# A graph-attention block with a ternary feed-forward: smaller key blocks, tables set and read tile by tile, and a pairs' stage with three pairs in work

## The diff under test

- A key block holds 8 chunks instead of 16, in two buffers used in turn, so a block is fetched while the one before is compared; the comparisons run on into the values' stage.
- The two first weight slabs are loaded ahead of the tables. Each table has its own semaphore; two are set before the keys are fetched, three after. A scatter waits for its own table alone.
- The sums of the first node tile's layer norm go from VectorE to ScalarE, and the first slab's matmuls need only its high half at first.
- SyncE, not GpSimd, issues the reads of the tables, one node tile at a time; a tile is merged just ahead of its first score.
- A turn of the pairs' stage projects pair i, scores pair i - 1 and finishes pair i - 2; q2 has two buffers. The low half of a pair's output goes to GpSimd (the last two stay on VectorE), both heads in one operation. There are 10 turns instead of 9.
- The additions of `bo` go into turns 3 to 5 of GpSimd; `hidden_scale` and the thresholds come earlier. Of the 64 magnitude sums, stage one has 27 (18 before), the values 12 (14) and the pairs 25 (32).

```diff
-CPI = 16
+CPI = 8
+BLOCKS = -(-CH // CPI)
...
+CELL_BLOCKS = (0, 4, *range(CPI, CH, CPI))
...
+G_STAGE1, G_VALUES, G_PAIRS = (2, 4, 4, 4, 4, 3, 3, 3), (2, 1, 2, 1, 2, 1, 2, 1), (4, 3, 3, 3, 3, 3, 3, 3)
...
+LAG = 1
+TURNS = PAIRS + LAG + 1
...
+            sp.dma_start(raw[:, 0], w_slabs[0]).then_inc(raw_in[0], 16)
             sp.dma_start(cols_i[:], edge_cols).then_inc(edges_in, 16)
             sp.dma_start(bias[:], biases).then_inc(const_in, 16)
+            sp.dma_start(raw[:, 1], w_slabs[1]).then_inc(raw_in[1], 16)
...
-            sp.dma_start(raw[:, 0], w_slabs[0]).then_inc(raw_in[0], 16)
+            def set_table(t):
+                sp.dma_start(tables[t].rearrange("(n p m) o -> p n (m o)", n=NT, p=P),
+                             (zeros if t else first_table)[:]).then_inc(tables_set[t], 16)
+            def fetch_keys(b):
+                n = min(CPI, CH - b * CPI)
+                wait(sp, keys_used, b - 1)
+                sp.dma_start(key_bc[b % 2][:, 0:n * P],
+                             key_dram[b * CPI * P:(b * CPI + n) * P].partition_broadcast(P)).then_inc(key_in[b % 2], 16)
+            sp.wait_ge(first_made, NT + 1)
+            for t in range(2):
+                set_table(t)
             sp.wait_ge(key_out, 16)
-            sp.dma_start(key_bc[:, 0:CPI * P],
-                         key_dram[0:CPI * P].partition_broadcast(P)).then_inc(key_in, 16)
-            for j in range(1, 3):
-                sp.dma_start(raw[:, j], w_slabs[j]).then_inc(raw_in[j], 16)
-            sp.wait_ge(first_made, NT + 1)
-            sp.dma_start(tables[0].rearrange("(n p m) o -> p n (m o)", n=NT, p=P), first_table[:]).then_inc(tables_set, 16)
-            for t in range(1, TABLES):
-                sp.dma_start(tables[t].rearrange("(n p m) o -> p n (m o)", n=NT, p=P), zeros[:]).then_inc(tables_set, 16)
+            fetch_keys(0)
+            sp.dma_start(raw[:, 2], w_slabs[2]).then_inc(raw_in[2], 16)
+            for t in range(2, TABLES):
+                set_table(t)
+            fetch_keys(1)
             sp.dma_start(b1c[:], b1).then_inc(const_in, 16)
-            def fetch_keys(b):
-                n = min(CPI, CH - b * CPI)
-                sp.wait_ge(keys_used, b)
-                sp.dma_start(key_bc[:, 0:n * P],
...
+                if i == 3:
+                    sp.wait_ge(pool_lo, 1)
+                    sp.dma_start(bor, bo.partition_broadcast(P)).then_inc(bo_in, 16)
                 for j in range(2):
                     fetch_pair(i, j)
-                    for _ in range(G_PAIRS // 2):
-                        fetch_gamma(next(gammas))
+                    if i <= PAIRS:
+                        for _ in range((G_PAIRS[i - 1] + 1 - j) // 2):
+                            fetch_gamma(next(gammas))
+                if i == 1:
+                    sp.wait_ge(slab_done, STAGE1)
+                    for n in range(NT):
+                        for t in (TABLES - 1, *range(TABLES - 1)):
+                            sp.wait_ge(scattered[t], 16 * len(range(t, CH, TABLES)))
+                            sp.dma_start((mask_n, *table_sb)[t][:, n],
+                                         tables[t][n * P * N:(n + 1) * P * N].rearrange("(p m) o -> p (m o)", p=P)
+                                         ).then_inc(table_in[n], 16)
...
-            pool.wait_ge(tables_set, 16 * TABLES)
             for c in range(CH):
                 t, n = c % TABLES, c // TABLES
                 if c in CELL_BLOCKS:
                     pool.wait_ge(cells_made, CELL_BLOCKS.index(c) + 1)
                 if n:
                     pool.wait_ge(scattered[t], 16 * n)
+                else:
+                    pool.wait_ge(tables_set[t], 16)
                 g.indirect_dma_start(out=tables[t], out_offset=bass.IndirectOffsetOnAxis(ap=cell[:, c:c + 1], axis=0),
                                      in_=value[:, c:c + 1], in_offset=None, bounds_check=N * N - 1,
                                      oob_is_err=False).then_inc(scattered[t], 16)
-            for t, dest in enumerate((mask_n, *table_sb)):
-                pool.wait_ge(scattered[t], 16 * len(range(t, CH, TABLES)))
-                g.dma_start(dest[:], tables[t].rearrange("(n p m) o -> p n (m o)", n=NT, p=P)).then_inc(table_in[t], 16)
-            pool.wait_ge(b1_max, 1)
-            g.partition_all_reduce(hs[:, 1:2], hs[:, 0:1], P, bass.bass_isa.ReduceOp.max).then_inc(b1_all, 1)
...
+            def pv_low(f):
+                pool.wait_ge(pv_hi, f + 1)
+                g.tensor_tensor(hT_lo[:, f], pv_whole[:], hT_hi[:, f].bitcast(F32), ALU.subtract).then_inc(pv_lo, 1)
+            for i in range(1, PAIRS):
+                split_slot(2, KO + 4 + i, STAGE2 + 2 * i + 1)
+                if i > LAG:
+                    pv_low(i - LAG - 1)
+                split_slot(0, KO + 5 + i, STAGE2 + 2 * i + 2)
+                if i == 3:
+                    pool.wait_ge(b1_max, 1)
+                    g.partition_all_reduce(hs[:, 1:2], hs[:, 0:1], P, bass.bass_isa.ReduceOp.max).then_inc(b1_all, 1)
+                if i >= BO_FROM and i < BO_FROM + NT:
+                    pool.wait_ge(bo_in, 16)
+                    pool.wait_ge(h_made, 2 * NT)
+                    g.tensor_tensor(xs[:, i - BO_FROM], xs[:, i - BO_FROM], bor, ALU.add).then_inc(bo_added, 1)
...
-            pool.wait_ge(bo_in, 16)
-            pool.wait_ge(h_made, 2 * NT)
-            for n in range(NT):
-                g.tensor_tensor(xs[:, n], xs[:, n], bor[:], ALU.add).then_inc(bo_added, 1)
...
-            split(1)
+            a.activation(ew_s[:, 3], ew_s[:, 0], ACT.Exp, scale=-1.0)
             for ko in range(KO):
+                if ko == KO // 2:
+                    split(1)
...
+                def gamma(k):
+                    if i < PAIRS and k < G_PAIRS[i]:
+                        magnitudes()
+                turn(f, 2)
+                turn(f, 3)
+                gamma(0)
+                if i == PAIRS:
+                    split_out(3)
+                if i == TURNS - 1:
+                    split_out(6)
+                exp(p, 0)
+                exp(p, 1)
+                turn(f, 4)
+                turn(f, 5)
+                if i == PAIRS:
+                    split_out(4)
+                if i == TURNS - 1:
+                    split_out(7)
+                    eng.wait_ge(gsum_all, 2)
+                    signs(0, 0, 0)
+                gamma(3)
+                exp(p, 2)
+                exp(p, 3)
+                if i == PAIRS:
+                    split_out(5)
+                project_out(i, 0)
+                if i == 0:
+                    split_pair(0)
+                pv_move(f, 0)
+                pv_move(f, 1)
+                turn(p, 0)
+                turn(p, 1)
+                gamma(1)
+                pv_out(f)
+                exp(p, 4)
+                exp(p, 5)
+                gamma(2)
+                project_out(i, 1)
+                if i == 0:
+                    split_pair(1)
+            for i in range(TURNS):
+                stage2(i)
...
+            dve.wait_ge(w_lo_made, 1)
+            split(1)
+            split(2)
             compare(0, range(0, 4))
-            dve.wait_ge(w_lo_made, 2)
-            split(2)
             compare(0, range(4, CPI))
             for s in range(1, STAGE1):
                 low_q(s - 1)
                 split(s + 2)
-                if s >= 3:
-                    compare(s // 3, COMPARED[s % 3])
+                if s == 1:
+                    compare(1, COMPARED[0])
+                compare(s // 3 + 1, COMPARED[s % 3])
...
+                p, f = i - LAG, i - LAG - 1
+                turn(f, 2)
+                turn(f, 3)
+                norm(f, 4)
+                norm(f, 5)
+                if i == TURNS - 1:
+                    thresholds()
+                mask_scores(p, 0)
+                mask_scores(p, 1)
+                turn(f, 4)
+                turn(f, 5)
                 if i == PAIRS:
                     sum_magnitudes()
+                mask_scores(p, 2)
+                mask_scores(p, 3)
+                norm(p, 0)
+                norm(p, 1)
+                project_out(i, 0)
+                if i == 0:
+                    split_pair(0)
+                pv_sum(f, 0)
+                pv_sum(f, 1)
                 if i == PAIRS:
                     dve.wait_ge(w_hi_made, STAGE2 + 4 + 3)
                     v.tensor_tensor(wo_lo[:, 2], raw[:, WO_IN_SLOT[2]], wo_hi[:, 2].bitcast(F32),
                                     ALU.subtract).then_inc(wo_lo_made[2], 1)
+                turn(p, 0)
+                turn(p, 1)
+                mask_scores(p, 4)
+                mask_scores(p, 5)
+                if f >= PAIRS - 2:
+                    pv_low(f)
+                norm(p, 2)
+                norm(p, 3)
+                project_out(i, 1)
+                if i == 0:
+                    split_pair(1)
+            for i in range(TURNS):
+                stage2(i)
                 if i == PAIRS:
...
```

(159 more changed lines are left out.)

405 lines of the change are left out of this document (109 added, 296 removed).

## What the kernel has to compute

```python
h = layernorm(x)
q, k, v = h @ wq.T + bq, h @ wk.T + bk, h @ wv.T + bv
q2, k2, v2 = q @ wiq.T + biq, k @ wik.T + bik, v @ wiv.T + biv      # split into 16 heads
mask = full((N, N), -inf)
mask = mask.at[src, dst].set(softplus(edge_type_weights)[edge_type - 1])  # the last edge of a cell wins
# an empty diagonal cell gets the weight of the last type
attn = softmax(einsum('hnd,hmd->hnm', q2, k2) / 8 + mask)
x = x + (heads of attn @ v2) @ wo.T + bo
Wq1, Wq2 = ternary(W1), ternary(W2)     # clip(round(W / (mean(abs(W)) + eps)), -1, 1)
x = x + relu(layernorm(x) @ Wq1.T + b1) @ Wq2.T + b2
```

## Baseline

| | before |
|---|---|
| median of 3 runs | 555.85 us (552.81 to 556.32) |
| the profiled execution's own time | 556.06 us |
| its span | 554.0 us |
| TensorE (PE) busy | 481.0 us, 87% of the span |
| VectorE (DVE) busy | 347.5 us, 63% |
| ScalarE (ACT) busy | 320.7 us, 58% |
| GpSimd (POOL) busy | 212.4 us, 38% |
| share of the chain that ended last: PE, DMA, DVE | 37%, 18%, 18% |
| granted TensorE clock, mean | 0.966 of full speed |

### Its profile

The page is one execution under the profiler, slowest core; times in us unless marked ns, Lnnn a source line. Parts: engine busy times, 40 slices in busy tenths (PEclk is TensorE's granted clock), DMA queues, the critical chain, the costliest instruction groups (busy, mean ns, idle before and its releaser), DMA issues.

```text
span 554.0 us, 8037 instructions
## 1 busy us (share of the span) xinstructions
PE 481.0 (87%) x2610; PEld 370.3 (67%) x2610; DVE 347.5 (63%) x751; ACT 320.7 (58%) x548; POOL 212.4 (38%) x175
## 2 busy tenths in 40 slices
PE   0699978798999478889889989968999999999992
PEld 1699978798888366777678768856555555555550
DVE  5576655555324677777777876897556556556552
ACT  5245454337676356778777865315756756756740
POOL 4767777777776133424243343731000000000001
PEclk9799989988999969999999999989999999999997
DMA  6976576756999906353645437111755665656713
GB/s 222 350 250 241 216 289 265 299 197 248 340 382 322 396 18 228 123 190 146 227 142 194 159 117 264 51 64 59 240 196 188 219 200 188 221 194 192 221 41 114
DMA packets 35796, 113.75 MB, mean 205 GB/s; under 512 B 7030, under 2 KB 9404, under 8 KB 35004
## 3 DMA queue, kind: packets, MB, share of 16 engines
q1 hardware_dynamic: 31884, 110.46, 56.1%
q0 software_dynamic: 3888, 3.01, 1.8%
HBM read 108.82 MB, written 4.62 MB: 205 GB/s over the span
## 4 chain that ended last, share of the span: by engine, by line
PE 37%; DMA 18%; DVE 18%; issue 9%; POOL 7%; ACT 7%; SPq 2%; POOLq 0%; DVEq 0%
PE bank L1188 15%; PE bank L1222 15%; DMA mask_table<-value,cell 14%; POOL mask_table L395 7%; DVE probs L818 4%; DVE pT_lo L825 3%; DVE probs L809 2%; DMA table_sb<-mask_table 2%; DMA mask_table<-zeros 2%; PE bank L1012 2%; ACT probs L539 2%; PE bank L1014 2%; PE bank L1013 2%; DVE pv_whole L835 1%; DVE hT_lo L844 1%
## 5 line engine op out<-in xcount | busy, mean ns | idle before, releaser
L395 POOL DMA_INDIRECT mask_table<-value,cell x99 | 111.8, 1129 | 37.4 <-issue 23.5
L924 DVE SCALAR_TENSOR_TENSOR tern<-stream,thr,sgn 128x1024 f16<-128x1024 f32 x64 | 83.6, 1347 | 20.6 <-PE bank L1222 20.4
L488 ACT ACTIVATE stream<-stream 128x1024 f32<-128x1024 f32 x64 | 67.5, 1056 | 49.8 <-DMA stream<-in_ffn_slabs 49.4
L1188 PE MATMUL bank<-h_hi,tern 128*128 128x384 f16 (+2 forms) x272 | 83.6, 317 | 1.8 <-DVE h_lo L944 1.8
L1188 PE MATMUL bank<-h_lo,tern 128*128 128x384 f16 (+2 forms) x272 | 83.6, 317 | 0.0
L1012 PE MATMUL bank<-hT_hi,w_hi 128*128 128x384 f32 x192 | 67.9, 354 | 14.4 <-DVE w_lo L713 9.4
L612 ACT ACTIVATE sgn<-stream,thr 128x1024 f16<-128x1024 f32 x64 | 69.6, 1133 | 0.0
L1013 PE MATMUL bank<-hT_lo,w_hi 128*128 128x384 f32 x192 | 67.3, 351 | 0.0
L1014 PE MATMUL bank<-hT_hi,w_lo 128*128 128x384 f32 x192 | 67.1, 349 | 0.0
L439 POOL TENSOR_TENSOR xs<-xs,raw 128x512 f32<-128x512 f32 x2 | 2.5, 1267 | 162.7 <-ACT raw L653 162.7
L1222 PE MATMUL bank<-tern,act_hi 128*128 128x512 f16 x192 | 57.3, 379 | 1.1 <-DVE act_lo L977 1.1
(11 more groups left out here) (146 smaller groups left out, 999.2 us busy)
## 6 DMA issues: line engine op xcount, KB each, us to landing
stream<-in_ffn_slabs SPq DMA_DIRECT2D x128, 512.0 KB, 4.4
raw<-in_w_slabs SPq DMA_DIRECT2D x56, 512.0 KB, 5.5
probs<-key_scratch SPq DMA_DIRECT2D x6, 1024.0 KB, 4.8
mask_table<-zeros SPq DMA_DIRECT2D x4, 576.0 KB, 11.2
table_sb<-mask_table POOLq DMA_DIRECT2D x3, 576.0 KB, 9.0
mask_table<-value,cell POOLq DMA_INDIRECT x99, 5.0
xs<-in_x SPq DMA_DIRECT2D x3, 512.0 KB, 4.9
out<-xs SPq DMA_DIRECT2D x6, 256.0 KB, 2.2
```

Of the source, the lines that this page charges most:

```text
L395: g.indirect_dma_start(out=tables[t], out_offset=bass.IndirectOffsetOnAxis(ap=cell[:, c:c + 1], axis=0), in_=value[:, c:c + 1], in_offset= ...
L488: a.activation(stream[:, g % 4], stream[:, g % 4], ACT.Abs, accum_out=gacc[:, g:g + 1]).then_inc(gamma_done, 1)
L924: v.scalar_tensor_tensor(out=tern[:, m, u], in0=stream[:, 2 * m + u], scalar=thr[:, m:m + 1], in1=sgn[:, m, u], op0=ALU.is_gt, op1=ALU.min ...
L1188: ins = t_.matmul(bank[BANK_HID + u][:, at], tern[:, 0, u, ko * P:(ko + 1) * P], h[:, ko, at], start=(ko == 0 and part == 0), stop=(ko == ...
```

## Forecast, written ahead of the run

It took three stretches of TensorE idleness on the path that ends last as the bound: start and mask, turns, tail. 555.85 - 14.5 - 13 - 2 gave about 526 us, 8 times in 10 between 514 and 540.

## Measured

The kernel now needs 1.2% more time.

The changed kernel takes 562.86 us in the median of 4 runs (560.52 to 564.71), beside 554.33 us (552.81 to 556.32) for the kernel before on the same chip: a ratio of 1.0121, 95% interval [1.0079, 1.0164]. It is slower by 1.2%. The forecast was 526 us.

A forecast was written before the change was run, and what follows sets the result against it.

The forecast's parts named there:

- an earlier start and an earlier mask: Start and stage one up to the mask: second score of the pairs from 197.48 to about 183 us, 14 to 15 us gained.
- the tail: End of the pairs: thresholds, hidden_scale and the bias come earlier, the last pair's chain stays; 2 us gained.
- The mask: Before the pairs: scatters start earlier at an unchanged pace, tables read and merged faster; second score at about 183 us.
- earlier scatters: Stage one: scatters start some 4 to 5 us earlier, their pace of about 1.5 us staying.
- a shorter read and fewer merges: Before the second score: table read of 10.15 us shrinks to a first tile of about 3 us, one merge instead of three.
- The turns: Pairs' stage: a turn falls from 18.17 to 16.3 us, 1.9 less, seven times, 13 us gained.
- Its own way to the slower side: Scatters slowed by a sixth, mask 10 us later, turns gaining only 8 us: 558 us; slower by over 1% 0.02.
- The feed-forward: After the pairs: about 170 us of nearly full TensorE, claimed to be untouched.

## Review

### Why the forecast of 526 us was wrong

The forecast added three gains: 14.5 us from an earlier start and an earlier mask, 13 us from turns (one pair's first product to the next) of 16.3 instead of 18.17 us, and 2 us in the tail. Measured was 562.86 us beside 554.33, a ratio of 1.0121.

**The main cause: VectorE's norms are held by GpSimd's operations, and the new order starts them earlier beside these.** A norm (a multiplication of 128x384 by one scalar per partition, input and output in SBUF) takes 0.42 us alone. Started beside a GpSimd subtraction or addition of 2.4 us, it ended 0.2 us behind it and took up to 2.59 us. The 48 norms took 43.8 us in the changed kernel, 28.2 us in the kernel before and would take 20 us alone, and they stood on the chain: TensorE waited 15.9 us for them. With only the norm's form changed (an accumulator output that nothing reads, 0.61 us each, two of them inside one GpSimd operation without harm) the changed kernel fell to 547.66 us, 2.8% or 15 us less, and a turn to 15.2 us. The same form in the kernel before moved nothing (ratio 1.0005). So the loss belongs to the new order, not to the form. "SBUF — State Buffer" of the Trainium skill (section "Who interferes with whom") says that VectorE and GpSimd share a second pair of SBUF ports under an exclusive lock, which a scalar operation between SBUF tiles takes when it runs in a two-port mode, and that the form that also writes its accumulator does not; by that rule both forms behave as the traces show. No trace here shows the ports themselves, only who ends behind whom.

**The second cause: the reduction of b1 over the partitions was moved to where it is not hidden.** It is 0.38 us of work, but GpSimd does nothing for 7.2 us before it and 7.4 us behind it. In the kernel before such gaps (9.3 and 7.0 us) fell into the time when TensorE waited for the mask. Moved into the third turn, it stands in front of the split of the next weight slab; TensorE waited 8.5 us for that, and the turn took 25.4 us. With the reduction put back alone the kernel took 565.28 us (ratio 1.0166), since the pairs now start so early that the old place is on the path too: the first product came 7.3 us later, 4.8 us of which are mask merges on VectorE that were held beside GpSimd's late splits. With four edits (the norm's other form, the key blocks fetched later, one wait before the additions of b2 out, the reduction left out) the third turn took 15.2 us, where it had taken 25.3 us with the norm's form alone, and the kernel took 530.66 us, about 32 us less than the changed kernel. The first three edits had given 15, 2 and 4 us singly, which leaves about 11 us for the reduction. That share is a difference of uncertain terms, not a run of its own; the 10 us that the third turn lost agree with it. The "GPSIMD Engine Reference" of the Trainium skill (section 2.1, Instruction dispatch) puts about 6 us on the first call of a newly loaded routine, with no instruction visible for it; the trace has two gaps of over 7 us, one on each side, and does not show what fills them.

Point by point:

- *The mask.* The forecast had the second score of the first pair at 183 us instead of 197.48, of which 4 to 5 us were to come from earlier scatters and the rest from a shorter read and fewer merges; it came at 183.84. The time was right, but partly by luck. The scatters did not start earlier (31.48 us, before 30.03), because the first comparison now stands behind two weight splits on VectorE, one of them for a slab that is loaded behind the first tables. They were no faster either: the last one was issued at 173.50 us, before at 172.41, a pace of 1.45 us both times. What gained was the read and the merge alone: from the last scatter's issue to the second score 10.3 us, before 25.1, so 14.7 us where the forecast had some 10.
- *The turns.* Forecast were 16.3 us, worked out from 16.0 us of TensorE work in 18.17, with VectorE and ScalarE at 13.5 us each; seven such turns were to gain 13 us. They lost 12.8 us instead: 9.3 in the first six and 3.6 in the last, which had already taken 21.2 us before. That an order with three pairs in work can fill TensorE was right: without held norms a turn takes 15.2 us with TensorE busy all the time, even less than the 16.0 us. The step that failed is that the busy times of the other engines were taken over as fixed. VectorE's depends on when its operations start beside GpSimd's, and the trace before had one held norm of 1.3 us per turn on its chain; the forecast did not ask what ended it. Nor did it price the 15 us for which the reduction keeps GpSimd silent. Its own way to the slower side, 558 us, was near the measured time for other reasons: it had the scatters slowed by a sixth, and their pace stayed; it had VectorE and ScalarE stalling each other by their strict order, and with only the form of the norm changed the same order gave turns of 15.2 us.
- *The tail and the fill.* From the last pair's first product to the feed-forward 9.2 us went, where 2 were forecast. But a pipeline of three pairs also fills for longer: from the second score to the first product it is now 22.4 us, before 14.5, and without held norms it was still 22.1 us. The forecast had no term for this.
- *The feed-forward.* It was called untouched and took 6.6 us more. The additions of b2, held back by one new wait, fell on the first ternary operations of VectorE (6.65 us for two, 1.35 us for one alone), and TensorE waited 3.8 us and then ran at a lower granted clock (0.51 from 386 to 390 us). With that wait out alone the kernel took 558.28 us, about 4 us less.
- *The values' stage.* SyncE fetched the next keys ahead of the weight slabs and waited up to 9.8 us for the comparison of the block before, so two slabs took 12.8 us. With the fetch behind the slabs TensorE's 7.7 us of waits went, but the kernel gained only 1.8 us, which is within the noise: TensorE then waited 12.5 us for the mask instead. A hole ahead of a later gate costs only what the gate does not hide.

### What to carry to other kernels

Before an order is packed more tightly, look in the timeline for operations of VectorE that end just behind one of GpSimd: their length is not their own, and a new order can lengthen them without adding any work: the earlier such an operation starts beside GpSimd's, the longer it is held (1.3 us before, up to 2.6 us after). Where such an operation is on the chain, try a form that is not held, even if it is slower alone (0.61 us beat 0.42 us here by 15 us of kernel time; in the kernel before, where fewer norms were held, it gained nothing). An operation that costs an engine long silent gaps is cheap only in the shadow of another wait; if a change removes that wait, the gap comes out, wherever the operation is put.

### What was not expected of the hardware

- A scalar multiplication of 128x384 on VectorE took 0.42 us alone and up to 2.59 us beside GpSimd; the form with an accumulator output took 0.61 us (611 to 615 ns in all 48 cases), with 0.08 us for reading the accumulator, whatever GpSimd did.
- Two other kinds of VectorE operation were held too: two ternary operations of 128x1024 with two inputs in SBUF took 6.65 us beside GpSimd's additions, 1.35 us being one alone, and four merges of the mask took 7.24 us beside GpSimd's splits instead of 2.43. Subtractions that read PSUM beside GpSimd kept their 0.5 us.
- A reduction over the partitions of 0.38 us on GpSimd had 7.2 us of silence before it and 7.4 us behind it; put right behind the scatters, the two gaps were 6.45 and 11.5 us (with one cast between the reduction and the second gap).
